# Softplus as one ScalarE function, gates as tanh, and the first load of x in the weights' queue

## What was changed

Softplus becomes one ScalarE function that reads the PSUM bank and writes `decay` (its third pass and VectorE's step `total` are gone). The three sigmoid gates are written with sigmoid(v) = (1 + tanh(v/2))/2: the step that uses the gate adds 1, and the factors one half go into the weights of the output projection and of the last value product, and into D. Tanh runs under the table of Silu or of Sigmoid, whichever is loaded. The first part of x is loaded by the queue of the weights, behind the first 128 KB of them, instead of by ScalarE's queue. VectorE's list closes up over the missing steps, and `BANKS` is drawn anew.

```diff
+            sp.dma_start(whole[:, :, first], x_in[:, :, first]).then_inc(x_first, 16)
             sp.dma_start(w_in[:, INNER:], w_in_t[:, INNER:]).then_inc(z_in, 16)
...
-            act.dma_start(whole[:, :, 0:2 * SPAN], x_in[:, :, 0:2 * SPAN]).then_inc(x_first, 16)
...
+                if name == "tanh":
+                    name = loaded[0] if loaded[0] in ("silu", "sigmoid") else "sigmoid"
...
+                    elif name == "softplus":
+                        nc.scalar.preload_act_table(ACT.Softplus)
...
-            def log_exp(c):
-                table("log")
+            def steps(c):
+                table("softplus")
                 for h in range(HALVES):
                     act.wait_ge(dt_ready, c * 2 + h + 1)
-                    nc.scalar.activation(state[:, c, h, :], psum_of("dt", c, h), ACT.Abs,
-                                         bias=vec[:, V_B_DT + h:V_B_DT + h + 1]).then_inc(dt_abs, 1)
-                for h in range(HALVES):
-                    act.wait_ge(dt_abs, c * 2 + h + 1)
-                    nc.scalar.activation(state[:, c, h, :], state[:, c, h, :], ACT.Exp, scale=-1.0).then_inc(dt_exp, 1)
-                for h in range(HALVES):
-                    act.wait_ge(dt_exp, c * 2 + h + 1)
-                    nc.scalar.activation(state[:, c, h, :], state[:, c, h, :], ACT.Ln, bias=1.0).then_inc(dt_ln, 1)
+                    nc.scalar.activation(decay[:, c, h, :], psum_of("dt", c, h), ACT.Softplus,
+                                         bias=vec[:, V_B_DT + h:V_B_DT + h + 1]).then_inc(dt_sum, 1)
...
-                nc.scalar.activation(gate_pair[:, c % 2, :], psum_of("gate", c)[:, 0:P], ACT.Sigmoid).then_inc(gate_done, 1)
+                nc.scalar.activation(gate_pair[:, c % 2, :], psum_of("gate", c)[:, 0:P], ACT.Tanh, scale=0.5).then_inc(gate_done, 1)
...
-                nc.scalar.activation(r[c], psum_of("fr", c), ACT.Sigmoid).then_inc(r_done, 1)
+                nc.scalar.activation(r[c], psum_of("fr", c), ACT.Tanh, scale=0.5).then_inc(r_done, 1)
...
+                fv = w[:, W_FV:W_FV + P]
+                ts(fv, fv, 0.5, None, ALU.mult)
...
+                    lambda: ts(out_w, out_w, 0.25, None, ALU.mult),
...
-            def total(c):
-                for h in range(HALVES):
-                    dve.wait_ge(dt_ln, c * 2 + h + 1)
-                    stt(out=decay[:, c, h, :], in0=psum_of("dt", c, h), scalar=minus_b_dt[:, h:h + 1], in1=state[:, c, h, :],
-                        op0=ALU.max, op1=ALU.add).then_inc(dt_sum, 1)
...
-                tt(state[:, c], xconv[:, c], b_gate[:, c % 2, :].unsqueeze(1).broadcast_to([P, HALVES, CHUNK]), ALU.mult
-                   ).then_inc(input_gated, 1)
+                stt(out=state[:, c], in0=b_gate[:, c % 2, :].unsqueeze(1).broadcast_to([P, HALVES, CHUNK]), scalar=1.0,
+                    in1=xconv[:, c], op0=ALU.add, op1=ALU.mult).then_inc(input_gated, 1)
...
-                tt(y4[c], psum_of("fv", c), r[c], ALU.mult).then_inc(rv_done, 1)
+                stt(out=y4[c], in0=r[c], scalar=1.0, in1=psum_of("fv", c), op0=ALU.add, op1=ALU.mult).then_inc(rv_done, 1)
...
-            pipeline((prepare, (1,)), (prepare_late, (3,)), (convolve, (0, 2, 4, 5, 8, 9, 10, 12)),
-                     (total, (6, 7, 18, 20, 22, 24, 32, 46)), (gate_conv, (11, 14, 23, 29, 34, 50, 76, 95)),
+            pipeline((prepare, (1,)), (prepare_late, (3,)), (convolve, (0, 2, 4, 5, 6, 7, 8, 10)),
+                     (gate_conv, (9, 12, 18, 23, 27, 42, 68, 87)), (gate_input, (11, 14, 20, 25, 30, 51, 70, 118)),
```

More of the change, by code:

```diff
@@ L98, in build @@
         inv_scale = sb("inv_scale", [P, 1])
-        minus_b_dt = sb("minus_b_dt", [P, HALVES])
-        alpha_bias = sb("alpha_bias", [P, HALVES])
+        four_d = sb("four_d", [P, HALVES])
         one_minus_mu = sb("one_minus_mu", [P, 2])
@@ L167, in build @@
                              "xconv_done", "z_done"))
-        dt_ready, dt_abs, dt_exp, dt_ln, dt_sum = (sem(n) for n in ("dt_ready", "dt_abs", "dt_exp", "dt_ln", "dt_sum"))
+        dt_ready, dt_sum = sem("dt_ready"), sem("dt_sum")
         gate_ready, gate_done, alpha_done, input_gated, gated_done, clipped = (
@@ L203, in pipeline @@
             turns = [(place, n, CHUNKS - len(places) + i) for n, (_, places) in enumerate(work)
-                     for i, place in enumerate(places)]
+                     for i, place in enumerate(places) if place is not None]
             for _, n, c in sorted(turns):
@@ L251, in mm @@
                 return nc.tensor.matmul(out, lhs_t, rhs, start=first, stop=last, skip_group_check=open_group)
-            BANKS = ("012345601234561023410562354163504124163501246350135246240135243601243502635062501653120514260354"
-                 "126054123064530153025042545105315341632165423546123045123605142306512435126510236520")
+            BANKS = ("012345601234561023410562341563401521563405216340523416410523412605412304623064305632540351460231"
+                 "546031542061320532043014313503253215624563142316542013542603514206354123546350426340")
             takes = []
@@ L442, in _ @@
         def _(act):
-            x_in = x_t.rearrange("p (b l) -> p b l", b=SEQS)
-            act.dma_start(whole[:, :, 0:2 * SPAN], x_in[:, :, 0:2 * SPAN]).then_inc(x_first, 16)
             act.dma_start(vec[:, :], vectors).then_inc(vec_in, 16)
@@ L460, in psum_of @@
             def psum_of(*key):
-                return bank[bank_of[key]]
+                return bank[bank_of[key if len(key) > 1 else key[0]]]
             def keep_x(c):
@@ L494, in conv_silu @@
                     nc.scalar.activation(xconv[:, c, h, :], state[:, c, h, :], ACT.Silu).then_inc(xconv_done, 1)
-            def log_exp(c):
-                table("log")
+            def steps(c):
+                table("softplus")
                 for h in range(HALVES):
                     act.wait_ge(dt_ready, c * 2 + h + 1)
-                    nc.scalar.activation(state[:, c, h, :], psum_of("dt", c, h), ACT.Abs,
-                                         bias=vec[:, V_B_DT + h:V_B_DT + h + 1]).then_inc(dt_abs, 1)
-                for h in range(HALVES):
-                    act.wait_ge(dt_abs, c * 2 + h + 1)
-                    nc.scalar.activation(state[:, c, h, :], state[:, c, h, :], ACT.Exp, scale=-1.0).then_inc(dt_exp, 1)
-                for h in range(HALVES):
-                    act.wait_ge(dt_exp, c * 2 + h + 1)
-                    nc.scalar.activation(state[:, c, h, :], state[:, c, h, :], ACT.Ln, bias=1.0).then_inc(dt_ln, 1)
+                    nc.scalar.activation(decay[:, c, h, :], psum_of("dt", c, h), ACT.Softplus,
+                                         bias=vec[:, V_B_DT + h:V_B_DT + h + 1]).then_inc(dt_sum, 1)
             def sigmoid_gates(c):
-                table("sigmoid")
+                table("tanh")
                 act.wait_ge(gate_ready, c + 1)
@@ L513, in sigmoid_gates @@
                     act.wait_ge(rows_kept[c - 2], 16)
-                nc.scalar.activation(gate_pair[:, c % 2, :], psum_of("gate", c)[:, 0:P], ACT.Sigmoid).then_inc(gate_done, 1)
+                nc.scalar.activation(gate_pair[:, c % 2, :], psum_of("gate", c)[:, 0:P], ACT.Tanh, scale=0.5).then_inc(gate_done, 1)
             def sigmoids(c):
                 table("sigmoid")
-                if c == 0:
-                    act.wait_ge(made, 1)
                 for h in range(HALVES):
@@ L522, in sigmoids @@
                     a = decay[:, c, h, :]
-                    nc.scalar.activation(a, a, ACT.Sigmoid, bias=alpha_bias[:, h:h + 1], scale=0.1).then_inc(alpha_done, 1)
+                    nc.scalar.activation(a, a, ACT.Sigmoid, scale=0.1).then_inc(alpha_done, 1)
             def square(n):
@@ L583, in gate_sigmoid @@
             def gate_sigmoid(c):
-                table("sigmoid")
+                table("tanh")
                 act.wait_ge(fr_ready, c + 1)
-                nc.scalar.activation(r[c], psum_of("fr", c), ACT.Sigmoid).then_inc(r_done, 1)
+                nc.scalar.activation(r[c], psum_of("fr", c), ACT.Tanh, scale=0.5).then_inc(r_done, 1)
             pipeline((keep_x, (0, 1, 4, 7, 10, 11, 14, 18)), (keep_z, (2, 6, 21, 23, 33, 36, 38, 47)),
-                     (conv_silu, (3, 5, 17, 19, 20, 22, 32, 39)), (log_exp, (8, 9, 25, 26, 27, 28, 35, 49)),
+                     (conv_silu, (3, 5, 17, 19, 20, 22, 32, 39)), (steps, (8, 9, 25, 26, 27, 28, 35, 49)),
                      (sigmoid_gates, (13, 16, 24, 29, 30, 40, 44, 52)), (sigmoids, (12, 15, 31, 34, 41, 42, 45, 55)),
@@ L620, in _ @@
             dve.wait_ge(vec_in, 16)
-            ts(minus_b_dt[:, :], vec[:, V_B_DT:V_B_DT + 2], -1.0, None, ALU.mult)
-            ts(alpha_bias[:, :], vec[:, V_B_DT:V_B_DT + 2], 0.1, None, ALU.mult).then_inc(made, 1)
+            ts(four_d[:, :], vec[:, V_D:V_D + 2], 4.0, None, ALU.mult)
             def prepare(_):
@@ L637, in prepare_late @@
                 ts(minus_bq[:, :], vec[:, V_BQ:V_BQ + 1], -1.0, None, ALU.mult)
+                fv = w[:, W_FV:W_FV + P]
```

(41 more changed lines are left out.)

## What the kernel has to compute

```python
dt = softplus(einsum('bli,oi->blo', dt_in, W_dt) + b_dt)
alpha = sigmoid(dt * 0.1)
B_gate = sigmoid(mean(Bm, axis=-1, keepdims=True))
gated = (1.0 - alpha) * B_gate * x_conv
alpha_c = clip(alpha, 0.01, 0.99)
h = linear recurrence over the tokens with alpha_c and gated
C_gate = sigmoid(mean(Cm, axis=-1, keepdims=True))
y = (h * C_gate + D * x_conv) * silu(z)
out = einsum('bli,hi->blh', y, W_out)
x = layernorm(x + out)            # then an fp8-like linear block, attention
...                               # over the 8 sequences, each with a layer norm
r = sigmoid(einsum('btc,dc->btd', xr, W_r))
out = r * einsum('btc,dc->btd', square(relu(k)), W_v)
x = layernorm(x + out)
```

## Baseline

| | before |
|---|---|
| median of 3 runs | 244.6 us (243.23 to 244.63) |
| the profiled execution's own time, its span | 244.94 us, 243.1 us |
| mean granted clock of TensorE | 0.979 |
| busy: TensorE, VectorE, ScalarE | 200.8, 208.9, 212.5 us |
| chain that ended last, by engine | ScalarE 60%, VectorE 19%, TensorE 14%, issue 3%, DMA 2% |
| table loads on ScalarE | 25 of 1283 ns |
| Abs, Exp, Ln passes, mean of one (16 each) | 688, 636, 633 ns |

### One profiled run, no edit

The page is one execution under the profiler, slowest core; times in us unless marked ns, Lnnn a source line. Parts: engine busy times, 40 slices in busy tenths (PEclk is TensorE's granted clock), DMA queues, the critical chain, the costliest instruction groups (busy, mean ns, idle before and its releaser), DMA issues.

```text
span 243.1 us, 3948 instructions
## 1 busy us (share of the span) xinstructions
PE 200.8 (83%) x1466; PEld 94.7 (39%) x1466; DVE 208.9 (86%) x361; ACT 212.5 (87%) x359; POOL 0.2 (0%) x4
## 2 busy tenths in 40 slices
PE   0999968599947696398498998999989988989991
PEld 0464422144322242143135475435354555545330
DVE  1399979989999999989989999999999497699653
ACT  2559999999999999998369896899999897998994
POOL 0000000000000000000000000000000000000000
PEclk9999999979999999979889999999999999999999
DMA  6910000320204202202000000000001101000004
GB/s 178 382 51 0 1 1 3 93 81 25 62 0 105 69 3 88 86 1 88 1 0 3 3 3 0 3 0 0 4 0 43 47 3 46 3 0 0 33 31 155
DMA packets 12866, 10.29 MB, mean 42 GB/s; under 512 B 864, under 2 KB 11552, under 8 KB 12848
## 3 DMA queue, kind: packets, MB, share of 16 engines
q1 hardware_dynamic: 11664, 9.51, 12.4%
q10 hardware_dynamic: 1184, 0.53, 0.8%
HBM read 7.91 MB, written 2.13 MB: 41 GB/s over the span
## 4 chain that ended last, share of the span: by engine, by line
ACT 60%; DVE 19%; PE 14%; issue 3%; DMA 2%; ACTq 0%; DVEq 0%
PE psum L251 14%; ACT L456 5%; ACT silu_z L538 4%; ACT silu_z L540 4%; ACT L458 4%; ACT state L500 4%; ACT silu_z L531 4%; ACT decay L523 4%; ACT xconv L494 4%; ACT state L504 3%; ACT state L507 3%; ACT state L480 3%; ACT silu_z L488 3%; ACT xp L479 2%; DMA xT<-x_t 2%
## 5 line engine op out<-in xcount | busy, mean ns | idle before, releaser
L251 PE MATMUL psum<-silu_z,mean_w 128*128 128x512 f32 x64 | 34.7, 633 | 8.7 <-ACT silu_z L531 8.7
L251 PE MATMUL psum<-xT,w_in 128*128 128x512 f32 x64 | 32.9, 650 | 9.9 <-DMA xT<-x_t 6.2
L670 DVE SCALAR_TENSOR_TENSOR state<-xp,vec,state 128x512 f32<-128x512 f32 x48 | 32.5, 744 | 5.1 <-ACT state L480 5.1
L251 PE MATMUL psum<-xconv,comb 128*128 128x512 f32 x64 | 30.8, 630 | 5.5 <-ACT xconv L494 4.5
L538 ACT ACTIVATE silu_z<-psum,eps 128x512 f32<-128x512 f32 x32 | 22.0, 687 | 7.2 <-PE psum L251 7.0
L251 PEld LDWEIGHTS psum<-xT,w_in 128*128 128x128 f32 x64 | 12.1, 204 | 26.5 <-issue 16.6
L251 PE MATMUL psum<-state,w 128*128 128x512 f32 x32 | 17.0, 657 | 6.5 <-DVE state L729 4.2
L251 PEld LDWEIGHTS psum<-xconv,comb 128*128 128x128 f32 x64 | 12.3, 199 | 23.0 <-issue 14.0
L540 ACT ACTIVATE silu_z<-silu_z 128x512 f32<-128x512 f32 x32 | 20.2, 630 | 1.0
L251 PEld LDWEIGHTS psum<-silu_z,mean_w 128*128 128x128 f32 x64 | 11.1, 193 | 22.6 <-ACT silu_z L531 16.7
L706 DVE TENSOR_TENSOR_SCAN state<-decay,state 128x1024 f32<-128x1024 f32 x8 | 18.3, 2292 | 0.3
(11 more groups left out here) (111 smaller groups left out, 397.2 us busy)
## 6 DMA issues: line engine op xcount, KB each, us to landing
b_gate<-gate_rows_kept SPq DMA_DIRECT2D x8, 256.0 KB, 3.2
c_gate<-gate_rows_kept SPq DMA_DIRECT2D x8, 256.0 KB, 3.8
out_t<-c_gate SPq DMA_DIRECT2D x8, 256.0 KB, 2.2
xT<-x_t SPq DMA_DIRECT2D x1, 1536.0 KB, 9.2
w<-weights SPq DMA_DIRECT2D x1, 576.0 KB, 9.6
xT<-x_t ACTq DMA_DIRECT2D x1, 512.0 KB, 5.3
w<-weights SPq DMA_DIRECT2D x1, 512.0 KB, 5.7
w_in<-w_in_t SPq DMA_DIRECT2D x2, 128.0 KB, 3.2
```

Of the source, the lines that this page charges most:

```text
L251: return nc.tensor.matmul(out, lhs_t, rhs, start=first, stop=last, skip_group_check=open_group)
L670: stt(out=part, in0=xp[:, c % 2, h, :, tap:tap + SPAN], scalar=vec[:, col:col + 1], in1=part, op0=ALU.mult, op1=ALU.add).then_inc(after, 1)
```

## Expected

The prediction took ScalarE and VectorE to share the limit from about 25 to 106 us. VectorE's smaller saving of 8 us, 0.5 us from x and some 2 us of waits gave about 10.5 us: 234 us, range 228 to 241.

## Measured

Change in run time: -4.3%.

| | before | after |
|---|---|---|
| median | 244.62 us (243.23 to 244.70) | 233.66 us (233.49 to 233.75) |
| ratio | | 0.957, 95% interval 0.954 to 0.960 |
| profiled execution's own time, its span | 244.94, 243.1 us | 233.60, 231.8 us |
| mean granted clock of TensorE | 0.979 | 0.969 |
| busy: TensorE, VectorE, ScalarE | 200.8, 208.9, 212.5 us | 199.3, 198.6, 195.3 us |

The account below looks back on a forecast made before the run.

Parts of the forecast that it names:

- VectorE and ScalarE share the limit between 25 and 106 us: From about 25 to 106 us both engines are nearly full, so a change pays only as far as it relieves both.
- Softplus lasts as long as the Abs pass: ScalarE's single remaining pass per half: Softplus taken to last 0.64 us on the chain, like the Abs pass.
- the table loads stay at 24 after the first: ScalarE's table loads: one sigmoid load falls away, one Softplus load comes in for chunk 7, leaving 24.
- the smaller saving, VectorE's, sets the gain: ScalarE's removed passes save 16.6 us on the chain, VectorE nets about 8 us; the smaller saving sets the gain.
- VectorE's net is about 8 us: VectorE: max-and-add removed, 9.4 us on the chain, less 0.7 us for halving weights and 0.5 us for the gate product.
- VectorE's waits, 2 us: VectorE's waits for ScalarE shrink, adding some 2 us to the gain.
- The earlier x, 0.5 us: Load of x at the start, ahead of the weights in one queue: lands up to 1 us sooner or unchanged, 0.5 us.
- the lead carries to the end: Behind 106 us nothing is removed, and the lead won before should carry to the kernel's end.

## Review

### Why the prediction was right in sum, and where its terms were not

The main cause: the change takes work from two engines whose lists were both nearly full up to the first layer norm, and most of the fall comes only because it takes from both. It removes two ScalarE passes per half (32 in all) and one VectorE pass per half (16). With the VectorE pass alone put back the kernel took 240.47 us, with the ScalarE passes alone put back 242.34 us, with both back 244.34 us, the time before; with neither, 233.66 us. ScalarE's saving alone thus brought 1.6% and VectorE's alone 0.6%, both together 4.3%.

- That VectorE and ScalarE share the limit between 25 and 106 us: held. In the kernel before ScalarE idled 0.2 us and VectorE 3.1 us between 25 and 75 us. The Trainium skill, "Perfetto Trace Analysis", section "Identifying the Most-Contended Engine", advises to judge VectorE and ScalarE by occupancy and to optimise the engine with the highest one first. ScalarE at 87% against VectorE at 86% names ScalarE here, and its relief alone was worth 1.6%, less than half the gain. The next engine's occupancy had to be read too.
- That Softplus lasts as long as the Abs pass, and that the table loads stay at 24 after the first: held, 689 against 688 ns, and 25 loads in each profile. The Trainium skill, "ScalarE: Activation LUTs", section "What ACT_TABLE_LOAD costs", states one rate for every function and about 1283 ns for every load; the 1283 ns of each load in this profile agree. It adds a drain of about 1380 ns to each switch; here a load of 1.28 us started at 72.50 us, 0.03 us behind the pass before it, and the next pass at 73.79 us, right behind the load, so that the drain does not show and a switch costs 1.3 us.
- That the smaller saving, VectorE's, sets the gain: held. ScalarE was free for the first square of the first layer norm 12.6 us earlier and then waited 2.81 us for the matmuls that start with VectorE's output; VectorE's output came 9.8 us earlier, and so did the square. That the last two are equal is chance: before, ScalarE came 1.75 us after its input, and after, the matmuls in between lasted some 1.7 us longer at a lower granted clock.
- That VectorE's net is about 8 us (eight pairs of passes at 1.17 us, 9.4 us, less 0.7 us for halving two weight blocks and 0.5 us for a changed product with a gate): mis-sized in all three terms. The 1.17 us is that of the one pair that lies on the chain; on VectorE's list a pair holds the engine for 1.32 us, so eight hold it for 10.6 us. The halving took 0.22 and 0.29 us. The product that was charged runs from 161.6 us on, far behind the stretch in question, and kept its time (684 ns, 687 before). The net is 10.6 - 0.5 = 10.1 us, and VectorE's busy time fell by 10.3 us over the whole span. But two of the eight pairs lie behind the first product of VectorE for the layer norm; ahead of it, from 25 us on, its busy time fell by 8.0 us. That this is the 8 us of the forecast is luck.
- VectorE's waits, 2 us: held. From 25 us up to that product it idled 1.8 us less (3.3 to 1.5 us).
- The earlier x, 0.5 us: this step failed. x landed 0.15 us sooner (5.92 against 6.07 us). VectorE was 0.43 us ahead when it came to the late weights (19.45 to 19.02 us), and that went into halving them: the convolution behind them started at 23.20 us before and at 23.24 us after. With the load back on ScalarE's queue the kernel took 233.46 us, no more than with it moved.
- That the lead carries to the end: held. A square of the second layer norm started at 119.19 us before and at 107.70 us after, 11.5 us apart, and the spans differ by 11.3 us. The lead grew from the 9.8 us of the first square because VectorE's passes of chunks 6 and 7 (2.6 us) and ScalarE's of chunk 7 fall away behind VectorE's product for that square; part of that went again in waits (one of VectorE for ScalarE is 1.64 us after and 0.41 us before).

So the mechanism was right, and the forecast of 234 us met 233.66 us in part by luck: the load of x brought nothing of its 0.5 us, and VectorE's net, put some 2 us too low, made up for that behind the first layer norm.

### What to carry to other kernels

When two engines are both near full in a stretch, a saving on one is worth only its lead over the other at their next meeting point; find that point, read on each side when it is reached and who waits there, and take work from both. Idle time that appears on the relieved engine just before the meeting point leads to the engine to relieve next, once the time of the engine in between is taken off it (here TensorE's, which its clock changed). A string or list that is drawn anew beside such a change is worth a run by itself before it is given credit.

### What the runs showed beside this

A wait at the meeting point can cost more than itself through TensorE's clock. Busy time of short stretches (length, then busy us, the granted clock ahead of the last two figures): the eight matmuls before the first output projection and the projection itself with its two matmuls that add x, first after the change, then with the load of x back on ScalarE's queue:

```profile
66.50:70.20 3.70, 3.68 (x8) 1.44 (x8) 3.55 (x7) 3.65 (x6) 0.00 (x0) 1.00 0.78 233
73.10:77.70 4.60, 4.56 (x10) 1.62 (x14) 4.53 (x6) 1.78 (x4) 0.00 (x0) 0.63 0.00 0
```

```profile
67.90:71.60 3.70, 3.65 (x8) 1.44 (x8) 3.55 (x6) 3.65 (x7) 0.00 (x0) 1.00 0.81 239
74.30:77.20 2.90, 2.84 (x10) 1.16 (x14) 2.87 (x4) 2.00 (x3) 0.00 (x0) 1.00 0.00 0
```

In the first run TensorE idled 2.92 us and then did the projection at a granted clock of 0.63, in 4.56 us; in the second it idled 2.70 us and did the same at 1.00, in 2.84 us. Of its two levels, 1.2 and 2.4 GHz, the first run thus spent much of this stretch at the lower. So the second run, whose `gate_z` came 1.2 us later, squared 0.5 us earlier, and both spans are 231.8 us. With VectorE's pass put back TensorE idled 8.10 us there and the projection took 5.50 us at 0.50. The length of the wait alone does not decide: with ScalarE's passes put back, the eight matmuls ahead of the projection came after idle times of 1.73 and 2.54 us with 1.1 us of work in between, and took 5.40 us at 0.69, where they take 3.68 us above:

```profile
74.70:80.20 5.50, 5.40 (x8) 2.01 (x8) 5.35 (x8) 5.39 (x8) 0.00 (x0) 0.69 0.56 162
```

What does decide was not tried.

The start varies too. The lead of 0.95 us at the first Silu of the convolution (17.58 to 16.63 us) comes with the first matmuls: weight loads stay at 0.33 to 0.34 us up to 10.60 us before and at 0.34 us up to 8.75 us after, and take 0.19 us behind that. With x on ScalarE's queue they stay at 0.34 us up to 11.28 us, though x landed as early. That run ended no later, but its projection ran at the full clock; what this lead is worth with the same clock at the projection is not shown.
